# First attention: four score banks, a ring of three single item banks, weighted sums in batches of eight with sixteen slots

**Trace summary.** One profiled execution on the slowest core, in us unless ns is written; L12 is line 12 of the kernel. 1 busy time (PEld: TensorE's weight loads), 2 busy tenths in 40 slices (PEclk: granted clock), 3 DMA queues, 4 the chain that ended last, 5 costly groups with the idle time before them and its releaser, 6 DMA issues. The chain is left out here.

```text
span 4462.0 us, 79474 instructions
## 1 busy us (share of the span) xinstructions
PE 3882.1 (87%) x22128; PEld 1864.4 (42%) x22128; DVE 2999.5 (67%) x5820; ACT 2297.8 (51%) x4267; POOL 1472.5 (33%) x1898
## 2 busy tenths in 40 slices
PE   7586888888888888877999699999999999999997
PEld 3274444444444444436777333333333333333326
DVE  7655666566556556515777688878777877787861
ACT  7631444444444444433333166766666666666772
POOL 1100555566656666553444111111111111111110
PEclk9797999999999999888999699999999999999999
DMA  4266010101011010004554512222222222222206
GB/s 142 98 237 248 15 55 6 53 8 53 16 46 53 6 55 6 5 12 144 170 170 156 106 31 44 46 42 44 45 44 45 44 45 44 45 44 45 44 6 230
DMA packets 267700, 306.02 MB, mean 69 GB/s; under 512 B 67450, under 2 KB 218106, under 8 KB 261114
## 3 DMA queue, kind: packets, MB, share of 16 engines
q1 hardware_dynamic: 267258, 300.78, 26.0%
HBM read 166.11 MB, written 125.83 MB: 65 GB/s over the span
## 5 line engine op out<-in xcount | busy, mean ns | idle before, releaser
L1532 ACT ACTIVATE attend_probs<-attend_score_ps 128x512 f32<-128x512 f32 (+3 forms) x2560 | 1204.6, 540 | 648.9 <-PE attend_score_ps L1487 639.3
L820 ACT ACTIVATE attend_probs<-attend_score_ps,attend_scale_u 128x512 f32<-128x512 f32 x1024 | 647.9, 684 | 855.9 <-PE attend_score_ps L741 820.5
L1576 DVE TENSOR_REDUCE attend_part<-attend_chunk_ps 128x1 f32<-128x512 f32 x1536 | 991.8, 682 | 87.7 <-PE attend_chunk_ps L1458 84.6
L846 POOL TENSOR_TENSOR attend_sum_p<-attend_sum_p,attend_probs 128x512 f32<-128x512 f32 x640 | 844.9, 1349 | 472.0 <-ACT attend_probs L820 472.0
L1458 PE MATMUL attend_chunk_ps<-attend_ks,attend_qs 96*128 96x512 bf16 (+3 forms) x2560 | 919.4, 366 | 71.0 <-DMA attend_v<-v 33.0
L1487 PE MATMUL attend_score_ps<-attend_qs,attend_ks 97*128 97x512 bf16 (+3 forms) x2560 | 895.6, 357 | 42.3 <-DMA attend_qs<-attend_row 16.7
L869 DVE TENSOR_REDUCE attend_part<-attend_item_ps 128x2 f32<-128x1024 f32 x512 | 624.3, 1224 | 362.4 <-PE attend_item_ps L752 362.3
L1560 POOL TENSOR_SCALAR_AFFINE_SELECT attend_probs<-attend_probs 128x128 f32<-128x128 f32 x1024 | 296.4, 292 | 1587.6 <-ACT attend_probs L1532 1562.2
L1581 DVE CUSTOM_DVE_ANT_0 attend_masked_out<-attend_chunk_ps,program_upper 128x128 f32<-128x128 f32 (+3 forms) x1024 | 491.0, 486 | 230.8 <-PE attend_chunk_ps L1458 209.2
L1470 PE MATMUL attend_pv_ps<-attend_probs,attend_v 128*32 128x512 f32 (+3 forms) x5120 | 611.1, 550 | 0.5 <-POOL attend_probs L1560 0.5
L1458 PEld LDWEIGHTS attend_chunk_ps<-attend_ks,attend_qs 96*128 96x128 bf16 x2560 | 250.6, 99 | 851.8 <-DVE attend_part L1576 401.3
(11 more groups left out here) (203 smaller groups left out, 4246.4 us busy)
## 6 DMA issues: line engine op xcount, KB each, us to landing
attend_v<-v SPq DMA_DIRECT2D x24, 1024.0 KB, 21.5
parts<-between_parts SPq DMA_DIRECT2D x96, 256.0 KB, 2.5
attend_qs<-parts SPq DMA_DIRECT2D x96, 256.0 KB, 8.2
attend_ks<-parts SPq DMA_DIRECT2D x96, 256.0 KB, 17.1
qk_hi<-project_hi SPq DMA_DIRECT2D x32, 512.0 KB, 4.2
qk_lo<-project_lo SPq DMA_DIRECT2D x32, 512.0 KB, 5.3
v<-between_vs SPq DMA_DIRECT2D x64, 256.0 KB, 3.7
recurrence_xin<-in_L_attn_x SPq DMA_DIRECT2D x16, 512.0 KB, 4.3
```

Source lines behind the costliest of these rows:

```text
L820: e.activation(probs[:, x % RING, w], score_ps[:, (x * W + w) % BANKS], ACT.Exp, scale=scale_u[:, s.side, w:w + 1]).then_inc(exp_done, 1)
L846: e.tensor_tensor(sum_p[:, s.slot, w], a, probs[:, x % RING, w], ALU.add).then_inc(added_p, 1)
L1532: e.activation(probs[:, x % RING, off:], score_ps[:, x % BANKS, off:], ACT.Exp, scale=DH1 ** -0.5).then_inc(exp_done, 1)
L1576: e.tensor_reduce(part[:, h, j, 1 + kc:2 + kc], src, AX.X, ALU.max).then_inc(chunk_read, 1)
```

**Timings so far.**

| What | Value |
| --- | --- |
| time, median of three runs | 4475.99 us (4457.39 to 4476.67) |
| the profiled execution: its time / its span | 4464.12 us / 4462.0 us |
| busy share of the whole span | PE 87%, VectorE 67%, ScalarE 51%, GpSimd 33% |
| first attention, from 435 to 2003 us: busy | PE 1318.62, VectorE 903.75, ScalarE 666.99, GpSimd 924.69 us |
| granted TensorE clock, mean of that stretch | 0.95 |
| one block there, from one reciprocal (L897) to the next | 46.47 us (1046.36 to 1092.83) |
| row maxima of a chunk of two banks (L869) | 1.22 us mean, 512 of them |
| one exponential of one bank (L820) | 0.68 us mean, 1024 of them |
| one GpSimd add (L846) | 1.35 us mean, 640 of them |

**Computes.**

```python
Qk = take(Q, idx) * g ; Kk = take(Kt, idx) * g ; Vk = take(V, idx) * g
scores = einsum('bksd,bktd->bkst', Qk, Kk) / sqrt(64)
attn = softmax(scores, axis=-1)
out = einsum('bkst,bktd->bksd', attn, Vk)
...
```

**Change tried.** Scores get four banks (two tiles) for three. The item ring becomes three banks of one head each for two of two heads, so a chunk is now two items, each with its own matmul, wait and reduction; the finish becomes three items (sums, and two half turns). The weighted sums come in two batches of eight tiles, after tiles 1 and 9, for four of four, after tiles 1, 5, 9 and 13; the finish moves from tile 5 to tile 9. The ring of exponentials grows from 8 to 16 tiles.

```diff
@@ -601,7 +601,7 @@
     HALF = P // W
     units = B * K0 // W
     n_blocks = units * QB
-    RING, BANKS = 8, 3
+    RING, BANKS, SLOTS = 16, 4, 3
     hi_v, lo_v = (a.rearrange("r (u w) d n -> u r (w d) n", w=W) for a in (qk_hi, qk_lo))
     v0_v = v0.rearrange("b p t (k e) -> b k p t e", k=K0 // W)
     o0_v = o0.rearrange("(b q s p) (k e) -> b k q p s e", b=B, p=P, s=S, k=K0 // W)
@@ -609,8 +609,8 @@
     by_pool = [x for x in range(KT) if x % 4 != 3]
     NV, NP = W * (len(by_vector) - 1), W * (len(by_pool) - 1)
 
-    VALUES_AT = {1: (-1, 12, 16), 5: (0, 0, 4), 9: (0, 4, 8), 13: (0, 8, 12)}
-    PEAK_AT, FINISH_AT = 1, 5
+    VALUES_AT = {1: (-1, 8, 16), 9: (0, 0, 8)}
+    PEAK_AT, FINISH_AT = 1, 9
 
     def present(t):
 
@@ -618,11 +618,11 @@
         items = []
         for x in range(KT):
             if far:
-                items.append(("chunk", x))
+                items += [("chunk", x, w) for w in range(W)]
             if mid and x == PEAK_AT:
-                items.append(("peak", x))
+                items.append(("peak", x, 0))
             if prev and x == FINISH_AT:
-                items.append(("finish", x))
+                items += [("sums", x, 0), ("turn", x, 0), ("turn", x, 1)]
         return items
 
     ALL = present(1)
@@ -642,18 +642,18 @@
 
         t = body_of(at)
         items = present(t) if isinstance(t, int) else ALL
-        for n, (kind, y) in enumerate(items):
+        for n, (kind, y, part) in enumerate(items):
             if y == x:
                 number = first_item(t) + n
-                slot = number % 2 if isinstance(t, int) else (sum(len(present(b)) for b in range(-2, 1)) + n) % 2
-                yield kind, number, slot
+                slot = (number if isinstance(t, int) else first_item(1) + n) % SLOTS
+                yield kind, part, number, slot
 
     def finish_number(t):
 
         items = present(t + 1) if isinstance(t, int) else ALL
-        return first_item(t + 1) + [kind for kind, _ in items].index("finish")
-
-    assert len(ALL) % 2 == 0
+        return first_item(t + 1) + items.index(("turn", FINISH_AT, 1))
+
+    assert len(ALL) % SLOTS == 0
 
     with ExitStack() as ctx:
         sb, pb, sem = names(nc, ctx, "attend0")
@@ -669,9 +669,9 @@
         peak, row = sb("peak", [P, W * S]), sb("row", [W * S, 2, P], F32R)
         minus = sb("minus", [P, 2, BLOCK], F32R)
         u = sb("u", [P, BLOCK])
-        inv, factor = sb("inv", [P, W, S]), sb("factor", [P, W, S])
+        inv, factor = sb("inv", [P, S, W]), sb("factor", [P, S, W])
         out = sb("out", [P, 2, S, W, DH0])
-        score_ps, item_ps = pb("score_ps", [P, BANKS, BLOCK]), pb("item_ps", [P, 2, W, BLOCK])
+        score_ps, item_ps = pb("score_ps", [P, BANKS, BLOCK]), pb("item_ps", [P, SLOTS, BLOCK])
         pv_ps = pb("pv_ps", [P, BLOCK])
 
         gates_in, consts, scaled, staged = sem("gates_in"), sem("consts"), sem("scaled"), sem("staged")
@@ -680,7 +680,7 @@
         peaked, row_in = sem("peaked"), sem("row_in", 2)
         scores_ready, exp_done, pv_done = sem("scores_ready"), sem("exp_done"), sem("pv_done")
         added_v, added_p, summed = sem("added_v"), sem("added_p"), sem("summed")
-        u_ready, inverted, out_stored = sem("u_ready"), sem("inverted"), sem("out_stored", 2)
+        u_ready, factored, out_stored = sem("u_ready"), sem("factored"), sem("out_stored", 2)
         LOADS = 5
         block = ctx.enter_context(nc.Block())
 
@@ -700,8 +700,9 @@
                 if first is not None and first.q == 0:
                     load(first)
                 if mid is not None:
-                    for _, number, _ in (i for i in items_at(at, PEAK_AT) if i[0] == "peak"):
-                        e.wait_ge(item_read, number + 1)
+                    for kind, _, number, _ in items_at(at, PEAK_AT):
+                        if kind == "peak":
+                            e.wait_ge(item_read, number + 1)
                     for w in range(W):
                         e.dma_start(minus[w * HALF:w * HALF + 1, mid.slot].bitcast(F32).rearrange("o (s p) -> o s p", s=S),
                                     row[w * S:(w + 1) * S, mid.slot].bitcast(F32)).then_inc(row_in[mid.slot], 16)
@@ -742,21 +743,19 @@
                         if n == 3:
                             mm.then_inc(scores_ready, 1)
 
-            def chunk(s, x, number, slot):
+            def chunk(s, x, w, number, slot):
                 j, kc = x // QB, x % QB
-                if x == 0:
+                if x == 0 and w == 0:
                     e.wait_ge(unit_in[s.side], (s.uses + 1) * 16 * LOADS)
-                wait(e, item_read, number - 1)
-                for w in range(W):
-                    rows = slice(w * HALF, (w + 1) * HALF)
-                    mm = e.matmul(item_ps[:, slot, w], q_hi[rows, s.side, s.q * BLOCK + j * P:s.q * BLOCK + (j + 1) * P],
-                                  k_hi[rows, s.side, kc * BLOCK:(kc + 1) * BLOCK], start=True, stop=True)
-                mm.then_inc(item_ready, 1)
+                wait(e, item_read, number - (SLOTS - 1) + (1 - w))
+                rows = slice(w * HALF, (w + 1) * HALF)
+                e.matmul(item_ps[:, slot], q_hi[rows, s.side, s.q * BLOCK + j * P:s.q * BLOCK + (j + 1) * P],
+                         k_hi[rows, s.side, kc * BLOCK:(kc + 1) * BLOCK], start=True, stop=True).then_inc(item_ready, 1)
 
             def turn_peak(s, number, slot):
                 e.wait_ge(peaked, s.t + 1)
-                wait(e, item_read, number - 1)
-                e.transpose(item_ps[0:W * S, slot, 0, 0:P], peak[:], ident).then_inc(item_ready, 1)
+                wait(e, item_read, number - SLOTS + 1)
+                e.transpose(item_ps[0:W * S, slot, 0:P], peak[:], ident).then_inc(item_ready, 1)
 
             def pv(s, x):
                 if x == 0:
@@ -767,17 +766,23 @@
                                   probs[:, x % RING, w], start=(x == 0), stop=(x == KT - 1))
                 mm.then_inc(pv_done, 1)
 
-            def finish(s, number, slot):
-
-                e.wait_ge(u_ready, s.t + 1)
+            def total_sums(s, number, slot):
+
                 e.wait_ge(summed, (s.t + 1) * W)
-                wait(e, item_read, number - 1)
+                wait(e, item_read, number - SLOTS + 1)
                 for w in range(W):
                     for j in range(S):
-                        e.matmul(item_ps[:, slot, 1, w * S + j:w * S + j + 1], sums[:, w, j * P:(j + 1) * P], ones[:],
-                                 start=True, stop=True)
-                for j in range(S):
-                    mm = e.transpose(item_ps[:, slot, 0, j * P:(j + 1) * P], u[:, j * P:(j + 1) * P], ident)
+                        mm = e.matmul(item_ps[:, slot, w * S + j:w * S + j + 1], sums[:, w, j * P:(j + 1) * P], ones[:],
+                                      start=True, stop=True)
+                mm.then_inc(item_ready, 1)
+
+            def turn(s, half, number, slot):
+                if half == 0:
+                    e.wait_ge(u_ready, s.t + 1)
+                wait(e, item_read, number - SLOTS + 1)
+                for i in range(S // 2):
+                    j = half * S // 2 + i
+                    mm = e.transpose(item_ps[:, slot, i * P:(i + 1) * P], u[:, j * P:(j + 1) * P], ident)
                 mm.then_inc(item_ready, 1)
 
             def body(at):
@@ -786,19 +791,21 @@
                     if cur is not None:
                         score(cur, x)
                     items = list(items_at(at, x))
-                    for kind, number, slot in items:
+                    for kind, w, number, slot in items:
                         if kind == "chunk":
-                            chunk(far, x, number, slot)
+                            chunk(far, x, w, number, slot)
                     if x in VALUES_AT:
                         d, lo, hi = VALUES_AT[x]
                         if at(d) is not None:
                             for y in range(lo, hi):
                                 pv(at(d), y)
-                    for kind, number, slot in items:
+                    for kind, half, number, slot in items:
                         if kind == "peak":
                             turn_peak(mid, number, slot)
-                        if kind == "finish":
-                            finish(prev, number, slot)
+                        if kind == "sums":
+                            total_sums(prev, number, slot)
+                        if kind == "turn":
+                            turn(prev, half, number, slot)
 
             pipelined(e, n_blocks, 2 * QB, body, ahead=2)
 
@@ -862,11 +869,11 @@
             e.tensor_tensor(scale[:], scale[:], gate[:], ALU.mult).then_inc(scaled, 1)
             e.wait_ge(scaled, 2)
 
-            def read(s, x, number, slot):
+            def read(s, x, w, number, slot):
                 e.wait_ge(item_ready, number + 1)
                 if x == 0:
                     wait(e, peaked, s.t)
```

(37 more changed lines are left out.)

**After the run.** The edit saved 2.5% of the run time.

The changed kernel takes 4361.28 us, the median of four runs (4351.7 to 4372.86), against 4476.33 us before; the ratio is 0.9753 with a 95% interval of 0.9717 to 0.9789, so it is 2.1% to 2.8% faster. The profiled execution has a span of 4350.0 us, 112 us less than before. Nearly all of it comes out of the first attention: its first maxima product starts at 410.9 us (411.7 before), and its last finish now begins at 1893.7 us, 107.5 us earlier than at 2001.2.

The account below looks back on a forecast made before the run. It took the TensorE-ScalarE loop as the old bound and VectorE's list as the new; tiles, batches, sums, adds and normalising, less 2.6 us, gave 43.2 us a block, 3.3 less, 105 us over 32 blocks: 4370 us, 4290 to 4460.

Parts of the forecast that it names:

- The old bound and its end: First attention: with three score banks TensorE waits 0.54 us for an exponential in a 1.96 us tile; four banks end this.
- The new pace of 1.27 us a tile: First attention, plain tile with four score banks: TensorE about 1.15 us, two exponentials 1.26, two single reductions 1.25; 1.27 taken.
- VectorE's list as the new bound: First attention: with three single item banks every VectorE add stops TensorE; VectorE idles through a batch, 4.84 us before, doubled by eight.
- The size of the adds: VectorE's adds and totals per block 7.3 us: tiles 7 and 11 up to 2.36 each, tile 15 1.29, total about 1.3.
- The peak, the row and the normalising: Block of the first attention: normalising and peak were put at about 1 us.
- sums and turns: Block of the first attention: sums and turns were put at 2.6 us, beside 14.6 us for two batches.
- The block before: First attention: a block before the change takes 46.5 us, the start for the predicted 43.2 us, 3.3 less.
- The way to the other side: Clock drops behind TensorE's gaps: four stretches a block, 1.7 us each, block 50 us, kernel near 4570; slower by over 0.5%: 0.14.

**Why the prediction was right, and where its terms were not.**

**The cause.** The gain comes from the fourth score bank, which lets TensorE start the scores of the next tile without waiting for an exponential of the present one. The changed kernel with three score banks for four took 4531.68 us, slower than before by 1.5%; with four it is 2.5% faster. The batches of eight are no part of the gain: with the finish at tile 9 and sixteen slots they made the kernel before 0.65% slower (4487.94 us), and the changed kernel with batches of four and the finish at tile 5 put back took 4260.84 us, 100 us less than with batches of eight (each as a ratio to the kernel before that was measured beside it: 0.955 against 0.9753, some 90 us). Nor is the ring of three single item banks: with three score banks and batches of eight, the kernel took 44 us more with it (4531.68 us) than with two double item banks (4487.94 us).

**The old bound and its end: right.** The prediction said that a plain tile takes 1.96 us because TensorE waits 0.54 us for an exponential, and that a fourth bank ends this. The idle time in front of the first score product fell from 242.5 to 6.8 us over the stage. One reading in it was off and entered no sum: it had the five products of a tile end 1.26 us after they start, where in the trace before the tile that starts at 1002.45 us ends its last product about 1.42 us later, which with the wait of 0.54 us makes the 1.96.

**The new pace of 1.27 us a tile: right.** Where neither an add nor a batch comes between, six tiles of VectorE's maxima take 7.67 us, which is 1.28 a tile.

**VectorE's list as the new bound: right in the main.** The prediction said that with three single item banks each of VectorE's adds stops TensorE, and that VectorE sits idle under a batch because its adds stand behind the peak and the finish. In the trace after, two of the four stop TensorE for long: 2.40 us at the add of tile 11 and 2.27 us at the totals. At the add of tile 7 it is 0.56 us, and at that of tile 15 no wait is listed:

```profile
1032.78 0.60 PE L752 MATMUL attend_item_ps<-attend_k_hi,attend_q_hi 64*128 64x512 f32 x2 [2.40 <-DVE attend_part L876]
...
1051.94 0.59 PE L752 MATMUL attend_item_ps<-attend_k_hi,attend_q_hi 64*128 64x512 f32 x2 [2.27 <-DVE attend_part L876]
```

VectorE is idle 6.34 and 7.82 us under the two batches, where twice the 4.84 us of before would be 9.7. With the adds and totals moved under the batches the kernel took 4183.92 us, 177 us less than the change itself (as ratios 0.9367 against 0.9753, some 172 us).

**The size of the adds: too small.** The prediction had 7.3 us of adds and totals in a block, with 1.3 us for the totals and up to 2.36 us for each of tiles 7 and 11. They measured 1.28 + 2.80 + 1.29 + 2.68 = 8.05 us: tile 7, where GpSimd was nearly idle, took about half of what was put down, and the totals, with GpSimd adding at the same moment, took twice. Taken from start to start, the four are 7.75 us. The peak, the row and the normalising came to 1.70 us for about 1 us, and 0.91 us of further waits of VectorE was not counted; VectorE's idle time under the batches, sums and turns was 14.16 us, for 14.6. With 20.36 us for the maxima of 16 tiles, that makes the 44.88 us of the block in the trace, for the predicted 43.2.

**The block before: too small as well.** The prediction started from one block of 46.5 us, which ran at full clock. Over the first 28 intervals between reciprocals the mean before was 48.30 us and after it is 45.38 us: both lie about 2 us above the predicted pair of 46.5 and 43.2, and the saving is 2.92 us for 3.3. Of these, the blocks of before that took 50 us or more are those with the lowest granted clock, 0.93 and less: one at 1.00 took 46.4 us and one at 0.90 took 51.2 us (by windows: the length, then busy us and count of PE, PEld, VectorE, ScalarE, GpSimd, then the granted clock, DMA share and GB/s):

```profile
754.90:806.10 51.20, 43.57 (x246) 22.59 (x245) 30.18 (x32) 20.84 (x33) 28.40 (x22) 0.90 0.02 6
...
905.60:952.00 46.40, 39.33 (x246) 20.28 (x245) 28.01 (x30) 20.84 (x33) 29.56 (x22) 1.00 0.02 7
```

**What it left out: the edge.** The last blocks have no maxima to make for blocks ahead. There VectorE's bound is absent, and the block that took 51.2 us took 37.6. The granted clock was higher in it too, 0.95 against 0.87; how much each of the two gave is not shown. Before and after, the view by windows of that block:

```profile
1915.10:1966.30 51.20, 40.36 (x214) 19.53 (x216) 7.01 (x13) 20.84 (x33) 27.48 (x22) 0.87 0.02 6
```

```profile
1838.20:1875.80 37.60, 35.79 (x214) 18.50 (x213) 10.15 (x12) 20.14 (x33) 28.84 (x22) 0.95 0.03 8
```

The first 28 intervals give 82 us; the three behind them give 40 us more. The first finish begins 14.7 us later than before, as it has moved to a later tile, and with that taken off the 107.5 us are left. That the prediction's 105 us came so near was in part luck: a saving that was taken too large in the steady blocks was made good by the last blocks, so that the total was nearer than its terms.

**The way to the other side: it came in part.** The prediction feared a stretch of half clock behind each stop of TensorE, four in a block at 1.7 us apiece, and 4570 us. The stops came, up to 2.5 us long, but not each had such a stretch behind it. In the block of 44.88 us there is one, behind the stop of 2.40 us, and none behind that of 2.27 us:

```profile
1034.00:1037.00 3.00, 3.00 (x15) 2.31 (x12) 2.08 (x5) 1.66 (x3) 1.74 (x2) 0.50 0.00 0
```

The preceding block has three, a mean clock of 0.89, and took 46.74 us, 1.86 us more. Of the first 28 blocks 21 are at 0.96, six at 0.89 and one at 0.90, which took 51.0 us. The kernel before had such stretches as well: from 526.5 to 1700 us the mean granted clock after is 0.94, against 0.96 before from 511.8 to 1700 us, and 0.98 with the adds under the batches (516.7 to 1600 us). So the change lowered the clock a little, but far less than four stretches a block would; this block has 0.96 and took 44.5 us:

```profile
616.00:660.50 44.50, 39.22 (x248) 21.57 (x248) 29.67 (x47) 20.54 (x33) 29.10 (x22) 0.96 0.35 125
```

**What to carry to other kernels.**

Look for the shortest ring between the bounding engine and its reader: one more bank took away a wait of 0.54 us at every tile, and three banks against four decided between 1.5% slower and 2.5% faster. Where one engine runs a long batch, see what the lists of the others hold at that place: here, with VectorE's adds put ahead of the item that waits for the batch, a block took 39.3 us on the mean of the first 28, and 45.4 us with the same adds behind it. That is 6.0 of the 7.75 us that the adds take, some 172 us in all. A change of several parts is best priced part by part, since here the fourth score bank earned more than the whole, and the batches of eight and the smaller item ring gave some of it back.

**What the runs showed of the hardware.**

VectorE's pair of adds with both operands in SBUF, the memory on the chip in which the exponentials and their sums lie, took 1.28 us where GpSimd was idle and, in the block of 44.88 us after the change, 2.68 to 2.80 us where GpSimd was adding as well. GpSimd's timeline of that block has it busy under the adds at 1029.32 us and under the totals at 1048.60 us, and idle until 1024.20 us, when the pair of adds that began at 1023.08 us was nearly done:

```profile
1024.20 2.54 POOL L853 TENSOR_TENSOR attend_sum_p<-attend_sum_p,attend_probs 128x512 f32<-128x512 f32 x2 [7.21 <-ACT attend_probs L827]
1027.35 8.38 POOL L853 TENSOR_TENSOR attend_sum_p<-attend_sum_p,attend_probs 128x512 f32<-128x512 f32 x6 [0.62 <-ACT attend_probs L827]
...
1046.54 15.78 POOL L853 TENSOR_TENSOR attend_sum_p<-attend_sum_p,attend_probs 128x512 f32<-128x512 f32 x12 [6.57 <-ACT attend_probs L827]
```

In the kernel before, the totals had fallen where GpSimd was idle, from 1037.58 to 1038.96 us, and took 1.28 us on VectorE:

```profile
1037.51 1.28 DVE L892 TENSOR_TENSOR attend_sums<-attend_sum_v,attend_sum_p 128x512 f32<-128x512 f32 x2
```

The Trainium skill, "SBUF — State Buffer", section "Who interferes with whom", states that a VectorE instruction with two SBUF inputs contends with a GpSimd instruction that reads SBUF; the trace agrees, with 2.80 us against 1.28 us for two pairs of the same size in one block. VectorE's single reductions of one PSUM bank kept their 0.68 us throughout (684 ns mean over 1024 of them, 668 to 694 ns).
